# Turning the next group's rows behind the values, in the first stage of a graph kernel

## The edit

In the loop over the groups up to TAIL, TensorE turned the destinations of group s at the head of step s and its sources behind the outputs of s-2. Now it turns both for group s+1 behind the values of s, ahead of turn_weighted and scores. ScalarE copied them at the head and in the middle of step s; now it copies both for s+1 behind apply_rows of step s, ahead of copy_weighted. Group 0 is turned and copied ahead of its step. The last three groups are as they were.

```diff
+            turn_src(0)
+            turn_dst(0)
             for s in range(TAIL):
-                turn_dst(s)
                 if edge(s - 2):
                     outputs(s - 2)
-                turn_src(s)
                 keys(s)
                 queries_of(s)
                 values(s)
+                if s + 1 < TAIL:
+                    turn_src(s + 1)
+                    turn_dst(s + 1)
...
                 if edge(s - 1):
                     turn_weighted(s - 1)
                 scores(s)
...
-                if edge(s):
-                    copy_dst(s)
+                if s == 0:
+                    copy_src(0)
+                    copy_dst(0)
                 if edge(s - 1):
                     weights(s - 1)
                 if s - 3 >= -AHEAD:
                     deviations(s - 3)
-                if edge(s):
-                    copy_src(s)
                 out_half(s - 4 + AHEAD - 1, 1)
                 out_half(s - 4 + AHEAD, 0)
...
+                if edge(s) and s + 1 < TAIL:
+                    copy_src(s + 1)
+                    copy_dst(s + 1)
                 if edge(s - 1):
                     copy_weighted(s - 1)
```

## The computation

```python
# layer 0 (attention over edges), x: 50000 x 128, 25000 edges sorted by dst
Q = (V[src] @ Wq + bq).reshape(-1, H, HD)
K = (V[dest] @ Wk + bk).reshape(-1, H, HD)
Vv = (V[dest] @ Wv + bv).reshape(-1, H, HD)
scores = einsum('ehd,ehd->eh', Q, K) / sqrt(HD) + (E @ Wb + bb)
alpha = softmax of scores over the edges of one dest
O = segment_sum(alpha[..., None] * Vv, dest) @ Wo + bo
x1 = layernorm(x + O)
# layer 1
h = x1 @ W
e = leaky_relu((h @ a1)[src] + (h @ a2)[dst], 0.2)
out = layernorm(x1 + segment_sum(softmax(e)[:, None] * h[src], dst))
```

## Baseline

| what | before |
| --- | --- |
| median of 3 runs | 1041.41 us (1038.23 to 1042.18) |
| the profiled execution, its span | 1043.45 us, 1041.7 us |
| busy share of the span | PE 63%, DVE 73%, ACT 68%, POOL 74% |
| of the stretch 240 to 280 us (40 us) | PE 31.0, DVE 38.6, ACT 38.6, POOL 30.6 us |
| granted TensorE clock, 80 to 480 us, by slices of 40 us | 0.83 to 1.00 of full speed |
| gathers of the first stage, POOL | 196 for sources (mean 960 ns), 196 for destinations (mean 961 ns) |
| chain that ended last, share of the span | POOL 52%, issue 18%, PE 8%, DMA 7%, DVE 5%, ACT 2% |

### Profiler output for the unedited kernel

How to read it: one execution, slowest core, us unless ns; L and a number is a source line. 1 busy time by engine, 2 the same in 40 slices (tenths; PEclk the granted TensorE clock), 3 DMA queues, 4 the chain that set the end, 5 groups by cost and what they waited for, 6 DMA issues and landing times.

```text
span 1041.7 us, 14313 instructions
## 1 busy us (share of the span) xinstructions
PE 660.4 (63%) x3271; PEld 449.7 (43%) x3271; DVE 758.5 (73%) x3537; ACT 703.7 (68%) x2048; POOL 766.9 (74%) x807
## 2 busy tenths in 40 slices
PE   0467777777777887778855565756557555555550
PEld 0245555555555565556545454655433111111110
DVE  4789999999998889897876676757556755555540
ACT  3659998999898888997715444534466865556550
POOL 7776777777777777777367777777746777777777
PEclk9988998999998889998958788777856987777865
DMA  7566786688976866764447878877745634444421
GB/s 202 177 209 186 229 264 201 222 280 255 295 224 197 263 205 212 235 223 155 146 129 244 309 246 280 256 259 242 255 157 156 208 123 137 138 136 137 133 96 35
DMA packets 89104, 209.87 MB, mean 201 GB/s; under 512 B 20602, under 2 KB 22793, under 8 KB 89008
## 3 DMA queue, kind: packets, MB, share of 16 engines
q1 hardware_dynamic: 63802, 161.20, 47.7%
q0 software_dynamic: 25216, 47.76, 15.0%
HBM read 122.85 MB, written 90.07 MB: 204 GB/s over the span
## 4 chain that ended last, share of the span: by engine, by line
POOL 52%; issue 18%; PE 8%; DMA 7%; DVE 5%; ACT 2%; SPq 0%; POOLq 0%; DVEq 0%
POOL xs L518 20%; POOL out_dram L524 18%; POOL h_res L518 14%; DMA xs<-x_all,row_tab 4%; DMA x1d_in<-x_all 2%; DVE match L1152 2%; PE psum L661 1%; PE psum L754 1%; PE psum L748 1%; PE psum L662 1%; DMA src_b<-src_t 1%; DVE dots L1448 1%; PE psum L616 1%; ACT yb L801 0%; PE psum L606 0%
## 5 line engine op out<-in xcount | busy, mean ns | idle before, releaser
L524 POOL DMA_INDIRECT out_dram<-yb,at_last x196 | 195.8, 999 | 71.2 <-issue 57.9
L518 POOL DMA_INDIRECT xs<-in_x,src_tab x196 | 188.2, 960 | 62.8 <-issue 59.1
L518 POOL DMA_INDIRECT xs<-x_all,row_tab x196 | 187.4, 956 | 63.6 <-issue 56.1
L518 POOL DMA_INDIRECT h_res<-in_x,dst_tab x196 | 188.3, 961 | 59.7 <-issue 59.7
L801 ACT ACTIVATE h_res<-node_in,shift,rstd 128x128 f32<-128x128 f32 (+1 forms) x392 | 155.9, 484 | 0.3 <-DVE shift L1284 0.3
L1477 DVE SCALAR_TENSOR_TENSOR src_b<-src_b,same_prev 128x128 f32<-128x128 f32 x196 | 69.2, 353 | 90.4 <-ACT src_b L952 80.0
L801 ACT ACTIVATE yb<-psum,shift,rstd 128x128 f32<-128x128 f32 x198 | 74.6, 457 | 84.5 <-DMA out_dram<-yb,at_last 81.0
L776 PE MATMUL psum<-src_b,ident_inv 128*128 128x512 f32 x90 | 68.9, 858 | 89.1 <-DVE src_b L1477 89.1
L961 ACT ACTIVATE xsT<-psum 128x512 f32<-128x512 f32 x48 | 28.7, 597 | 141.4 <-PE psum L754 141.1
L606 PE MATMUL psum<-h_res 128*128 128x512 f32 x98 | 59.6, 692 | 45.1 <-ACT h_res L808 45.1
L754 PE MATMUL psum<-ident,xs 128*128 128x128 f32 x192 | 40.3, 348 | 64.0 <-DMA xs<-x_all,row_tab 64.0
(11 more groups left out here) (312 smaller groups left out, 1760.5 us busy)
## 6 DMA issues: line engine op xcount, KB each, us to landing
x1d_in<-x_all SPq DMA_DIRECT2D x98, 256.0 KB, 3.1
node_in<-in_x SPq DMA_DIRECT2D x48, 512.0 KB
x_all<-h_res SPq DMA_DIRECT2D x48, 512.0 KB, 5.4
out_dram<-node_out SPq DMA_DIRECT2D x48, 512.0 KB, 3.6
x_all<-yb SPq DMA_DIRECT2D x49, 256.0 KB
src_b<-src_t SPq DMA_DIRECT2D x49, 256.0 KB, 7.4
agg_rows<-src_b SPq DMA_DIRECT2D x49, 256.0 KB, 3.3
node_in<-x_all SPq DMA_DIRECT2D x24, 512.0 KB, 5.8
```

Of the source, the lines that this page charges most:

```text
L518: return pool.indirect_dma_start(out=to, out_offset=None, in_=table, in_offset=bass.IndirectOffsetOnAxis(ap=idx, axis=0))
L524: return pool.indirect_dma_start(out=table, out_offset=bass.IndirectOffsetOnAxis(ap=idx, axis=0), in_=rows, in_offset=None, bounds_check=l ...
```

## Forecast, written ahead of the run

The first stage was taken as bound nearly equally by gathers and engines, the engines becoming the limit by about 2.5 us; late scores and earlier gathers, 1 us each, cancel. 1041.4 + 2.5 gave about 1044 us, range 1037 to 1054.

## Timing with the edit

Change in run time: +0.87%.

The changed kernel takes 1049.11 us (median of 10 runs, 1044.12 to 1052.94), the kernel before 1040.34 us (median of 10, 1036.70 to 1042.71). The ratio is 1.0087, with a 95% interval of 1.0062 to 1.0111: the change costs 0.9%, about 9 us. The execution profiled after took 1051.34 us, with a span of 1049.6 us.

The account below looks back on a forecast made before the run.

Parts of the forecast that it names:

- The likeliest outcome as stated: Whole kernel: time within 0.5% of before, chance 0.54; slower by over 0.5% had 0.36, faster by over 0.5% 0.10.
- the term that made the forecast slower: First stage, ScalarE's loop: two added turns of 0.60 us each lengthen it by about 0.45 us a step.
- two nearly level limits: First stage, 90 to 475 us: gathers at 10.0 us a group set the end, narrowly ahead of the other engines.
- 11.7 us of slack: First stage: TensorE stood for gathered rows only 8 times, 11.7 us in all, the gathers' narrow lead as limit.
- 41.4 us of waits for ScalarE's copy: First stage, TensorE: 36 waits of 1.15 us removed, lying inside an engine step and not on the gathers' path.
- two turns between values and turn_weighted: First stage: two turns of 0.60 us each delay ScalarE's loop by an estimated 0.45 us a step.
- at half clock the removed waits give about that back: First stage: at half clock no net delay; over 41 steps some 0.35 us each makes 14 us against 11.7 us slack.
- the late scores: End of first stage: scores held behind the last early turns add about 1 us.
- the earlier start of the gathers: First stage, GpSimd: 1 us remains of its gain, offsetting the scores; the faster case has gathers start 2.4 us earlier.
- GpSimd's only wait for TensorE: First stage: the single 2.4 us wait is removed because turn_src now comes ahead of the scores.
- the second stage stays as it is: Second stage: untouched by the change.
- The stated way to the faster side: First stage: loop does not lengthen, gathers stay the limit and start 2.4 us earlier, shorter tail: 1036 us.

## Review

### Why the prediction was right and where it went wrong

The forecast was 1044 us, slower by 2.5 us, with a range of 1037 to 1054 us; measured were 1049.1 us, slower by about 9 us. The time lies in the range, and the direction and the place, the first stage, held. The likeliest outcome as stated (0.54) was a change within 0.5%; it was 0.9%, which had 0.36. That the direction held was in part luck: the term that made the forecast slower, a longer step at full clock, did not come, and the loss came from the clock instead.

The main cause of the loss is TensorE's clock. The new order leaves TensorE one wait of 2.1 us per step, for the shares ahead of the values; its granted clock falls to 1.2 GHz at the end of this wait or soon behind it in about three steps of four, and the values and the next group's turns, which the next work of ScalarE waits for, then make the step about 1.2 us longer. With seven matmuls whose results nobody reads put into that wait, and nothing else changed, the kernel took 1039.1 us instead of 1049.1 us, and the clock between 90 and 330 us was 0.98 instead of 0.84.

Point by point:

- Said: the first stage has two nearly level limits, the gathers at 10.0 us a group and the other engines' loop, with 11.7 us of slack. This held. The gathers measure 10.1 us a group. The engines' step may not be that long, since they live on a lead: at 88 us, before the change, GpSimd had gathered eight groups and TensorE had made the keys of four. After the change TensorE waits for no gathered rows, where it had waited 8 times before, 11.7 us in all. With seven matmuls in its wait for the shares these waits are back (12.2 us), and so is the time of before.
- Said: taking away 41.4 us of waits for ScalarE's copy gains nothing, as they lie inside a step. They went down to 2.0 us and the kernel got no faster. The wait moved to the shares: 84.5 us there in 40 times.
- Said: two turns between values and turn_weighted lengthen the step by 0.45 us. This is the step that failed. At full clock the step got shorter, 8.67 us against 8.84 us. ScalarE comes to copy what turn_weighted made only 0.4 us after it is done, so the turns don't hold it up, and 0.15 of the 0.17 us were gained where it no longer waits for the queries.
- Said: at half clock the removed waits give about that back, and so the mean step grows by 0.35 us and the engines become the limit by 2.5 us. This failed as well. The share of half-clock time was taken as in the kernel before. Between 90 and 330 us it went from 15.9 to 74.5 us, and a step whose values and turns fall into it lasts 9.87 us. Forty steps took 378.9 us before (97.9 to 476.8 us) and 389.2 us after (97.2 to 486.4 us). Without the 11.7 us for gathered rows the steps before come to 367.2 us, so the engines' own step grew by 0.55 us. That the forecast had 0.35 us is chance: it was not made of a small delay in every step, but of 1.2 us in each step with a fall, 30 falls in these 40 steps against 10 before. Of the 22.0 us that the growth makes in forty steps, the slack took 11.7 us, and the last step starts its weights 8.0 us later (519.2 against 511.2 us).
- Said: at the stage's end the late scores cost about 1 us and the earlier start of the gathers is worth 1 us. The last four steps took 7.64, 7.88, 7.71 and 9.52 us, against 9.17, 7.88, 7.86 and 9.52 us before, so the cost did not show. GpSimd's last gather ended 4.6 us earlier, worth nothing while the engines are the limit.
- Said: GpSimd's only wait for TensorE, 2.4 us, goes away. It went down to 0.6 us.
- Said: the second stage stays as it is. It did: 534.1 us from the last keys to the end, in both.
- The stated way to the faster side, 1036 us, was that the loop does not lengthen and the gathers stay the limit. The kernel with seven added matmuls is that case and took 1039.1 us, level with before (ratio 0.9989, 0.9973 to 1.0006): the earlier start of the gathers is worth too little to be measured.

The two halves of the change are very unequal. With TensorE's new order and ScalarE's old one the kernel took 1084.8 us: the wait of 2.3 us then lay ahead of keys and queries, which ran at half clock, and most steps took 10.25 to 10.5 us, over the gathers' 10.1 us. With seven matmuls in that wait too it took 1041.6 us. So copying in the same step was right given the turns, but the pair has nothing to win, since the gathers were the limit, and something to lose.

The Trainium skill, page "TensorE: Matmul & The Clock Gate", section "HAM oscillation — how this bites in real kernels", describes loops in which each burst of matmuls starts at the low clock because the wait ahead of it let the clock go. The traces here agree in this: behind waits of 2.16 and 2.32 us the next matmuls ran at 1.2 GHz, and filling the waits brought the time back. The waits of its case are for transfers and last about 3 to 5 us. Here they are for VectorE and for ScalarE, and shorter ones were enough, though not each time.

What stays open: what exactly holds the clock. The steps of the kernel before have as much idle time in them, but in three waits (1.15, 0.6 and 0.5 us in the mean, for the copies and the products) with matmuls between, and the clock fell only three times in 240 us. TensorE was even less busy there, 184.1 against 190.6 us of the 240, so the mean busy time does not tell the two apart. Three added matmuls shortened the one wait to 1.7 us and added 0.7 us of work, and it fell three times. Length of the wait and work in it moved together in all these runs. The new order also puts three turns in a row, behind the values, which stood apart before; no run separates this from the single wait. The place of the fall does follow the wait: with TensorE's part alone it came at the keys, where the wait was then.

### What to carry to other kernels

Before reordering TensorE's work, don't only add up its waits; see where they end up. Several short waits merged into one can cost the full clock on the work that follows, and this hurts if that work is on the loop that sets the step. Compare matmuls of the same shape (1.05 against 1.92 us) and the granted clock in steps of half a microsecond ahead of any other reason. And the share of half-clock time of the kernel before can't be taken over into a forecast for another order; test it by filling the wait with matmuls whose results nobody reads.

### What the runs showed of the hardware

- More work made the kernel faster: seven more 128 x 128 matmuls per step took 10 us off the changed kernel and 43 us off the one with TensorE's part alone (1084.8 to 1041.6 us), though TensorE's busy time rose (674.9 to 715.8 us, and 702.2 to 709.0 us).
- The fall does not come behind each wait of the same length, nor always at its end. In the changed kernel a step with a wait of 2.15 us ran wholly at full clock at 226 us. Behind 2.16 us at 235 us the values ran at full clock (1.06 us) and the clock fell 1.1 us later, within the turn of the sources. Behind 2.16 us at 253 us the values were at half clock already.
- From step to step the fall slides: in the steps whose weights start at 251.1, 261.2, 271.0 and 280.9 us it came 2.2, 2.3, 2.7 and 3.0 us later. The steps of 8.67 to 8.72 us stand alone or in pairs between runs of slowed ones.
